# A fused attention and expert block on 8 cores: queries, bias table, patch means and sample transfers moved between queues and stages

### Which function is being tuned?

```python
def conv_attention(x):                        # x: 4 x 128 x 56 x 56, after group norm
    q = conv1x1(x, Wq, bq)
    o = gelu(bn(dwconv(dwconv(dwconv(q, dw1, 2), dw2, 2), dw3, 2)))   # 49 features, one per window
    off = tanh(conv1x1(o, off_w)) * ranges * 2.0                      # 784 offsets for each window
    samp = bilinear_gather(x, grid + off)                             # 128 x 49 windows x 784 samples
    k, v = conv1x1(samp, Wk, bk), conv1x1(samp, Wv, bv)
    attn = softmax(einsum('bwqc,bwcs->bwqs', window(q) * C**-0.5, k) + posembed[..., _RI, _CI])
    return conv1x1(unwindow(einsum('bwqs,bwcs->bwqc', attn, v)), Wp, bp)

x = x + conv_attention(_gn(x))
t = t + attention(layer_norm(t)); t = t + experts(layer_norm(t))      # t: the pixels of x as tokens
```

### Which lines change?

- The input image comes in seven pieces over two queues, the constants and taps with semaphores of their own; ScalarE instead of GpSimd makes the tap diagonals, and two dummy activations load function tables early.
- VectorE instead of GpSimd takes the rests and third parts of the query split, partly between convolutions, partly at the end; the store of the parts moves into the sampling stage, and with it the loads of the first row of queries (`stack_queries`).
- The means are written by 14 strided transfers across sets instead of 32, once all patches have landed.
- The bias table is loaded in eight pieces: the rows that the first row of windows reads by ScalarE in sampling, the others by SyncE in the first four windows.
- Samples are stored in four stores of four sets and three of two sets. The direct transfers are issued by ScalarE, but the last by SyncE right ahead of the last store.
- Two dummy products follow the last set, five the projected keys. Keys are projected two windows ahead instead of three, and the first window's stack is issued by ScalarE.

```diff
...
-FULL = NS // STORE
-LEFT_OVER = NS - FULL * STORE
+FULL = 4
+ENDS, END_STORE = 3, 2 * SET
+SLACK = FULL * STORE + ENDS * END_STORE - NS
 OFFSETS = (SETS - 1) * SET + C
-STORES = FULL + 1
+STORED = ((0, 2, 4, 5), (1, 3, 6))
...
+UNSEEN = BW - RS
...
+        self.samp = m.sb("samp", [C, self.RING, NS + SLACK])
+        self.first_queries = m.sb("q_window_stack_even", [KD, HEADS, ROWT], BF16)
+        self.q_in = [sems(f"q_window_in{i}") for i in range(2)]
...
+    def stack_queries(self, eng, d, row, stack):
+
+        for term, (qp, _) in enumerate(TERMS):
+            eng.dma_start(stack[term:KD:len(TERMS)],
+                          d["qw_parts"][qp, :, ROWT * row:ROWT * row + ROWT].rearrange("(h c) t -> c h t", c=HC)).then_inc(self.q_in[row % 2], DMA)
...
@@ in prepare
-                sp.dma_start(t[:, 0:FIRST * ROWT], d["x_win"][:, 0:FIRST * ROWT]).then_inc(x_in[0], DMA)
-                for dst, src in ((gmat, d["group_mean"]), (ident, d["identity"])):
-                    sp.dma_start(dst[:], src).then_inc(consts_in, DMA)
+                for i in range(0, WH, 2):
+                    sp.dma_start(t[:, cols_of(i)], d["x_win"][:, cols_of(i)]).then_inc(x_in[i], DMA)
+                    if i == 0:
+                        sp.dma_start(ident[:], d["identity"]).then_inc(ident_in, DMA)
+                sp.dma_start(gmat[:], d["group_mean"]).then_inc(gmat_in, DMA)
...
-                sp.wait_ge(third_part, BY_DVE)
-                sp.wait_ge(third_by_dve, WH - BY_DVE)
-                sp.dma_start(d["qw_parts"].rearrange("p c t -> c p t"), parts).then_inc(front.q_stored, DMA)
...
-                pool.wait_ge(params_in, PARAMS * DMA)
-                pool.wait_ge(consts_in, 2 * DMA)
-                for n in range(3):
-                    shape = [C, TAPS, C]
-                    pool.tensor_tensor(diagonals[:, n], ident[:].unsqueeze(1).to_broadcast(shape),
-                                       taps[:, n].unsqueeze(2).to_broadcast(shape), ALU.mult).then_inc(diag_ok, 1)
-                for i in range(WH):
-                    cols = slice(i * ROWT, (i + 1) * ROWT)
-                    pool.wait_ge(first_part, i + 1)
-                    pool.tensor_tensor(q_win[:, cols], q_win[:, cols], parts[:, 0, cols], ALU.subtract).then_inc(rest_ok, 1)
-                    if 0 < i <= BY_DVE:
-                        third(pool, i - 1, third_part)
...
+                def rest(i):
+                    dve.wait_ge(first_part, i + 1)
+                    dve.tensor_tensor(q_win[:, cols_of(i)], q_win[:, cols_of(i)], parts[:, 0, cols_of(i)], ALU.subtract).then_inc(rest_ok, 1)
+
+                def third(i):
+                    dve.wait_ge(second_part, i + 1)
+                    dve.tensor_tensor(parts[:, 2, cols_of(i)], q_win[:, cols_of(i)], parts[:, 1, cols_of(i)],
+                                      ALU.subtract).then_inc(front.third_part, 1)
...
+                for i in range(EARLY):
+                    rest(i)
                 dve.wait_ge(conv_mm, 2)
                 dve.tensor_copy(c2[:, 1:, 1:], conv_ps(RS // 2, RS // 2)).then_inc(conv_out, 1)
-                for i in range(BY_DVE, WH):
-                    third(dve, i, third_by_dve)
+                for i in range(EARLY, WH):
+                    rest(i)
+                for i in range(WH):
+                    third(i)
...
-                act.dma_start(t[:, FIRST * ROWT:], d["x_win"][:, FIRST * ROWT:]).then_inc(x_in[1], DMA)
-                for dst, src in ((wq[:], d["wq_t"]), (small[:, 0:1], d["bq"]), (small[:, 1:2], d["gamma"]),
-                                 (small[:, 2:3], d["beta"]), (taps[:], d["conv_taps"])):
+                for i in range(1, WH, 2):
+                    act.dma_start(t[:, cols_of(i)], d["x_win"][:, cols_of(i)]).then_inc(x_in[i], DMA)
+                    if i == 1:
+                        act.dma_start(taps[:], d["conv_taps"]).then_inc(taps_in, DMA)
+                act.dma_start(wq[:], d["wq_t"]).then_inc(wq_in, DMA)
+                for dst, src in ((small[:, 0:1], d["bq"]), (small[:, 1:2], d["gamma"]), (small[:, 2:3], d["beta"])):
                     act.dma_start(dst, src).then_inc(params_in, DMA)
-                act.dma_start(kept.bias[:], d["bias_table"]).then_inc(kept.bias_in, DMA)
+
+                act.wait_ge(ones_set, 1)
+                act.activation(func_sets[:, 0:1], ones[:, 0:1], ACT.Sqrt)
+                act.wait_ge(ident_in, DMA)
+                act.wait_ge(taps_in, DMA)
+                for n in range(3):
+                    for tap in range(TAPS):
+                        last = act.activation(diagonals[:, n, tap], ident[:], ACT.Copy, scale=taps[:, n, tap:tap + 1])
+                    last.then_inc(diag_ok, 1)
                 act.wait_ge(dve_done, TO_VAR)
                 act.activation(std[:], var[:], ACT.Sqrt).then_inc(gn_sqrt, 1)
+
+                act.activation(func_sets[:, 1:2], ones[:, 0:1], ACT.Gelu)
...
+                def second(i):
+                    act.wait_ge(rest_ok, i + 1)
+                    act.activation(parts[:, 1, cols_of(i)], q_win[:, cols_of(i)], ACT.Copy).then_inc(second_part, 1)
+
+                for i in range(EARLY):
+                    second(i)
...
+                    second(i)
...
-                pe.wait_ge(params_in, PARAMS * DMA)
+                pe.wait_ge(wq_in, DMA)
...
@@ in Front
-        yield from ((0, slice(32 * r, 32 * r + 3 * SC), slice(0, SHOTS)) for r in range(RS // (SHOTS * SC)))
-        for s in [RS - 1, *range(0, NS, RS)]:
-            q, i = divmod(s, SET)
-            r, k, j = i // (SHOTS * SC), i // SC % SHOTS, i % SC
-            step = SC if s == RS - 1 else 3 * SC
-            first = 32 * r + j + (step if s == 0 else 0)
-            yield q, slice(first, 32 * r + j + 2 * step + 1, step), slice(k, k + 1)
-
-    def patch_count(self, i):
-
-        return DMA * (1 + sum(self.piece_of(q) == i for q, _, _ in self.beyond()))
+        for r in range(RS // (SHOTS * SC)):
+            yield slice(32 * r, 32 * r + 3 * SC), slice(0, SHOTS)
+        shot, row = self.place(RS - 1)
+        yield slice(row, row + 2 * SC + 1, SC), slice(shot, shot + 1)
+        period = SET // math.gcd(SET, RS)
+        apart = period * RS // SET * SHOTS
+        for first in range(period):
+            shot, row = self.place(RS * first)
+            last = max(self.place(s)[0] for s in range(RS * first, NS, RS * period))
+            if first == 0:
+
+                yield slice(row + 3 * SC, row + 6 * SC + 1, 3 * SC), slice(shot, shot + 1)
+                shot += apart
+            yield slice(row, row + 6 * SC + 1, 3 * SC), slice(shot, last + 1, apart)
+
+    def place(self, s):
+
+        q, i = divmod(s, SET)
+        return SHOTS * q + i // SC % SHOTS, 32 * (i // (SHOTS * SC)) + i % SC
+
+    def wait_patches(self, eng):
+
+        eng.wait_ge(self.means_in, DMA * len(list(self.beyond())))
...
     def load_means(self, sp):
 
         sp.wait_ge(self.mean_ok, 1)
-        waited = set()
-        for q, rows, shots in self.beyond():
-            i = self.piece_of(q)
-            if i not in waited:
-                sp.wait_ge(self.patch_in[i], DMA)
-                waited.add(i)
-            n, count = len(range(*rows.indices(C))), shots.stop - shots.start
-            sp.dma_start(self.patch[rows, q, shots], self.mean_rows[0:n].unsqueeze(1).to_broadcast([n, count, C])).then_inc(self.patch_in[i], DMA)
+        for i in range(self.PIECES):
+            sp.wait_ge(self.patch_in[i], DMA)
+        shots_of = self.patch[:].rearrange("p q k c -> p (q k) c")
+        for rows, shots in self.beyond():
+            n, count = len(range(C)[rows]), len(range(SETS * SHOTS)[shots])
+            sp.dma_start(shots_of[rows, shots], self.mean_rows[0:n].unsqueeze(1).to_broadcast([n, count, C])).then_inc(self.means_in, DMA)
...
@@ in sample
+        BIAS_AT = (0, 2, PER + 1)
...
+        halves = [out_sb[0].rearrange("p w s -> p (w s)")[:, 0:NW * END_STORE], out_sb[0].rearrange("p w s -> p (w s)")[:, NW * END_STORE:],
+                  out_sb[1].rearrange("p w s -> p (w s)")[:, 0:NW * END_STORE]]
+        end_sb = [half.rearrange("p (w s) -> p w s", w=NW) for half in halves]
...
-                kept.load_for_windows(sp, d)
-                for u in range(STORES):
-                    sets = min(PER * (u + 1), SETS)
+                sp.wait_ge(front.third_part, WH)
+                sp.dma_start(d["qw_parts"].rearrange("p c t -> c p t"), front.q_parts[:]).then_inc(front.q_stored, DMA)
+                sp.wait_ge(front.q_stored, DMA)
+                kept.stack_queries(sp, d, 0, kept.first_queries)
+
+                def wait_copied(sets):
+
                     sp.wait_ge(act_out, 2 * sets)
                     sp.wait_ge(dve_out, 2 * sets)
-                    count = STORE if u < FULL else LEFT_OVER
-                    sp.dma_start(kept.samp[:, 0:kept.DIRECT, STORE * u:STORE * u + count], out_sb[u % 2][:, 0:kept.DIRECT, 0:count]).then_inc(
-                        direct[u % 2], DMA)
```

(102 more changed lines are left out.)

61 lines of the change are left out of this document (28 added, 33 removed).

### Where does the old version spend its time?

One profiled execution on the slowest core, in us unless ns is written; L12 is line 12 of the kernel. 1 busy time (PEld: TensorE's weight loads), 2 busy tenths in 40 slices (PEclk: granted clock), 3 DMA queues, 4 the chain that ended last, 5 costly groups with the idle time before them and its releaser, 6 DMA issues. The chain is left out here.

```text
span 1358.2 us, 27783 instructions; the slowest of 8 cores (1347.4 to 1358.2 us)
## 1 busy us (share of the span) xinstructions
PE 1248.7 (92%) x10686; PEld 707.9 (52%) x10686; DVE 979.8 (72%) x1925; ACT 816.8 (60%) x1409; POOL 216.9 (16%) x267
## 2 busy tenths in 40 slices
PE   4399589999999999999788899999999999999999
PEld 2377357777777777777451233333333333323444
DVE  4388367877778787877347798888989788724663
ACT  3367367776667676677350266666666766777542
POOL 4222232323232232321124000000000000000000
PEclk9699689999999999999796599999999999989999
DMA  8437897676776766663044000000000000001000
GB/s 279 156 143 296 261 218 186 170 181 164 179 176 175 179 173 169 173 171 99 16 127 149 0 1 7 1 7 3 5 7 1 19 1 19 4 3 31 6 7 12
DMA packets 114694, 134.97 MB, mean 99 GB/s; under 512 B 24488, under 2 KB 112087, under 8 KB 113151
## 3 DMA queue, kind: packets, MB, share of 16 engines
q1 hardware_dynamic: 113554, 126.89, 34.3%
q10 hardware_dynamic: 1008, 6.31, 1.4%
HBM read 41.15 MB, written 24.49 MB: 48 GB/s over the span
## 5 line engine op out<-in xcount | busy, mean ns | idle before, releaser
L1660 DVE TENSOR_REDUCE maxima_of_parts<-max_ps 128x1 f32<-128x448 f32 x686 | 383.8, 617 | 51.5 <-PE max_ps L1518 44.6
L1716 ACT ACTIVATE weights<-s_ps 128x768 f32<-128x768 f32 (+1 forms) x400 | 308.9, 823 | 147.1 <-PE s_ps L1533 146.5
L1518 PE MATMUL max_ps<-k_stack,q_stack 96*128 96x448 bf16 (+1 forms) x728 | 237.1, 378 | 3.0 <-DVE maxima_of_parts L1660 2.9
L998 DVE CUSTOM_DVE_ANT_1 minus_logits<-logits_ps,bias_table 128x784 f32<-128x784 f32 x196 | 189.4, 967 | 36.4 <-PE logits_ps L874 36.4
L1103 ACT ACTIVATE probs<-minus_logits,minus_max 128x784 f32<-128x784 f32 x196 | 185.2, 945 | 49.4 <-DVE minus_max L998 49.4
L1533 PE MATMUL s_ps<-q_stack,k_stack 99*128 99x384 bf16 (+1 forms) x800 | 197.8, 334 | 6.6 <-ACT weights L1716 5.7
L764 DVE COPY probs_turned<-turned_ps 128x512 f32<-128x512 f32 x196 | 135.6, 692 | 68.5 <-PE turned_ps L898 68.5
L1546 PE MATMUL sums_ps<-weights,values 128*32 128x384 f32 (+1 forms) x1600 | 175.7, 511 | 0.7 <-ACT weights L1716 0.3
L898 PE MATMUL turned_ps<-identity_w,probs 128*128 128x128 f32 x1176 | 163.6, 275 | 1.2 <-ACT probs L1103 0.9
L1518 PEld LDWEIGHTS max_ps<-k_stack,q_stack 96*128 96x128 bf16 (+1 forms) x728 | 66.6, 97 | 170.1 <-DVE maxima_of_parts L1660 133.1
L898 PEld LDWEIGHTS turned_ps<-identity_w,probs 128*128 128x128 f32 x1176 | 133.8, 141 | 26.9 <-issue 18.3
(11 more groups left out here) (220 smaller groups left out, 1414.6 us busy)
## 6 DMA issues: line engine op xcount, KB each, us to landing
k_window_stack<-k_window_parts SPq DMA_DIRECT2D x294, 196.0 KB, 4.0
samp<-scratch_samples SPq DMA_DIRECT2D x46, 360.0 KB, 3.2
scratch_samples<-samples_sb SPq DMA_DIRECT2D x3, 3528.0 KB, 12.3
scratch_samples<-parts_then_samples SPq DMA_DIRECT2D x2, 3528.0 KB, 11.8
bias_table<-in_bias_table ACTq DMA_DIRECT2D x1, 5408.0 KB, 32.0
q_window_stack<-scratch_qw_parts SPq DMA_DIRECT2D x42, 112.0 KB, 3.6
k_stack<-w SPq DMA_DIRECT2D x42, 112.0 KB, 2.3
patch<-in_patches SPq DMA_DIRECT2D x3, 1152.0 KB
```

What stands on the lines that cost most here:

```text
L998: dve.tensor_tensor_reduce(out=logit[:, g].rearrange("p (h r c) -> p h r c", h=2, c=RS), in0=wide_bank("logits", n, g)[:, :, 0:HS].rearran ...
L1518: last = pe.matmul(bank[size * place_of:size * place_of + size, 0:ROWT], qs[u][0:KD, j, first:first + size], ks[u][0:KD, j, keys], start=T ...
L1660: dve.tensor_reduce(most[:, half, i, kc:kc + 1], bank[:, 0:ROWT], AX.X, ALU.max).then_inc(max_out, 1)
L1716: act.activation(prob[:, k % RING, :, 0:width], sps[s % 2][:, :, 0:width], ACT.Exp, scale=float(HC ** -0.5)).then_inc(weights_ok, 1)
```

### How fast was the old version?

| what | value |
|---|---|
| time, median of 3 runs | 1355.54 us (1354.84 to 1366.28) |
| the profiled execution, its own time and span | 1360.08 us, 1358.2 us |
| spans of the 8 cores | 1347.4 to 1358.2 us |
| PE, DVE, ACT, POOL busy | 92%, 72%, 60%, 16% |
| stretch before sampling, 0 to 63.3 us | PE busy 23.2 us, granted clock 0.84, DMA share 0.63 |
| sampling, 63.3 to 149.5 us | PE 81.6, DVE 67.9, ACT 58.0 us busy, clock 0.96 |
| handover, 149.5 to 172.6 us | PE 7.3 us busy, clock 0.57, DMA share 0.92 |
| start of the windows, 172.6 to 183.6 us | PE 8.6 us busy, clock 0.54, DMA share 1.09 |
| bias table, one transfer of 5408 KB on ScalarE's queue | issue 0.67 us, landing 32.0 us |
| direct transfer of samples | issue 0.60 to 0.73 us |
| store of four sets, 3528 KB | landing 11.8 to 12.3 us |
| one key-stack transfer, 196 KB | issue 0.6 us, landing 4.0 us (median) |
| reciprocal of the standard deviation | 16.28 us |

### What was predicted before the run?

Preparation, the handover to the windows and the key stacks in the windows were taken to set the time where the change acts. 12 + 3.5 + 7.5 - 3.5 - 4 = 15.5 us saved, 1355.5 to 1340 us, range 1327 to 1352.

### Faster or slower?

The kernel now needs 1.1% less time.

The changed kernel took 1343.33 us (median of 4 runs, 1336.96 to 1465.98). The ratio to the kernel before is 0.9888, 95% interval 0.9858 to 0.9918, which on 1355.5 us is 15.2 us less (11.1 to 19.2).

The account below looks back on a forecast made before the run.

Parts of the forecast that it names:

- Preparation: Before sampling: 14 mean issues and no bias table ahead of the patches let sampling start earlier, about 12 us saved.
- the end of the query splitting on VectorE, about 51: In preparation: what is left to hold sampling once the means end earlier, at about 51 us.
- The means end before the features: In preparation: with 14 issues and no bias table ahead of the patches, mean transfers should be issued before features are ready.
- Direct transfer: Handover from sampling to windows: the last direct transfer, behind a smaller store, should save about 3.5 us.
- To the second window: Handover: loading queries earlier and sharing key issues over two queues should save about 7.5 us by the second window.
- Sampling: Sampling stage: ScalarE gets ten issues of about 0.65 us, of which 3.5 us is taken to be felt as loss.
- the ten issues on ScalarE: In sampling: ten added issues of about 0.65 us each on ScalarE, 3.5 us of them felt.
- Late key stacks: Windows, keys two ahead instead of three: about 1.3 us spare for the stack; 4 us lost where it lands late.
- The strongest rival: Windows: key stack 1 us late in each of 47, 47 us instead of 4, giving 1383 us; no separate chance given.

### Why was the prediction right in its time and wrong in several of its sizes?

The main cause of the outcome is the start of sampling: 41.0 us instead of 63.3 on the slowest cores (41.0 instead of 58.2 as the median of the cores), out of a gain of 23.4 us in their spans (19.9 in the median) and 15.2 us by the ratio of the timed runs. Three changes are behind it: 14 mean transfers instead of 32, no bias table in flight while the patches load, and the query split off GpSimd. With the 32 mean transfers put back alone sampling began at 52.0, with the whole bias table loaded at the start at 56.3, with the rests of the query split back on GpSimd at 48.0, and the middle core's span was 10, 10 and 7 us longer. The three shifts add up to 33 us where the whole moved 17 in the median, so the parts can't be added. The move off GpSimd, made alone in the kernel before, left the start at 58.4 and the time at 1355.6 us, as the means ended later than the features. And with the bias table back the 14 transfers, which wait for the last patch, began at 43 to 46 us, where the 32 of the kernel before began at 32 to 40. The smaller parts of the change in preparation (the image in seven pieces, the tap diagonals on ScalarE, the early function tables) were not put back alone; the query product starts at 15.6 us instead of 19.9 with them.

- **Preparation, forecast 12 us less.** The direction and the two named causes, fewer mean transfers and no bias table ahead of the patches, were right. The size was 22.3 us on the profiled cores and 17.2 in the median. The step that failed is "the end of the query splitting on VectorE, about 51"; it ended at 39.5. The working of this 51 is not given, but it comes out to within 1 us if old durations are put behind the new start of the convolution at 24.0: 14.5 us of products on VectorE and 5.9 us of TensorE's second convolution, with copies, rests and third parts as measured. The two took 5.9 and 3.7, which is 10.8 of the 11.5 us. The products were slow only because GpSimd worked beside them. They took 1219 ns in the median against 444 once GpSimd was idle, and 11.4 us in all instead of 5.9 when only the rests went back to GpSimd. The Trainium skill, page "SBUF — State Buffer", section "Who interferes with whom", states that a VectorE instruction with two inputs in SBUF and a GpSimd instruction that reads SBUF contend, and that the ports they share are an exclusive lock. By that rule the trace agrees: the products have two such inputs, and each slow one is about as long as a GpSimd subtraction of the time (1.18 us). TensorE's convolution was slow because TensorE had idled 9.4 us for those products, and its granted clock was 0.55; it was 0.56 again after 6.3 us of idling, with the rests back on GpSimd.
- **The means end before the features.** This failed in order: they ended at 40.2 us, the features were ready at 37.7. The chain of issues still binds on the profiled core; on four of the eight cores the split on VectorE (39.5 on the profiled core) ends later.
- **The spread of the cores.** The forecast read one core. In the profiled execution before, the cores began sampling between 55.7 and 63.3 us, after it within 1.5 us. That is why the profiled core gained 22.3 us there and the median core 17.2. How much of the spread belongs to the kernel stays open: with the query split moved in the kernel before, and the bias table still at the start, the cores began within 2.7 us.
- **Direct transfer, forecast 3.5 us less.** Right: from its issue to the key projection it was 3.44 us instead of 6.66, 3.2 less.
- **To the second window, forecast 7.5 us less.** From the key projection to the second window's first logits it was 17.6 us instead of 27.4, 9.7 less. Of this 5.7 came before the first logits; 4.2 of them are the earlier issue of the first key stack, which had stood behind the query loads on SyncE's queue. The other 4.0 are the first window, and at most 1.7 of them belong to its higher clock: it took 8.6 us at 0.59 of the clock without the dummy products and 6.9 at full clock. The earlier queries and the second issuing queue were not tested apart.
- **Sampling, forecast 3.5 us more.** It was 4.2 (3.8 in the median). Four of the ten issues on ScalarE, to which the forecast put it down, are not the reason: without them (the whole bias table at the start) sampling took 90.7 us to the last store's issue in the median of the cores, against 90.9 with them. The trace points to the direct transfers. Now beside the stores on the other queue, those of 216 KB landed after 13.3 to 17.9 us instead of 2.8, and one late landing held up a buffer for 2.9 us. No run put them back on the queue of the stores, so this is read from the trace and not shown. The rest, 0.5 to 0.9 us in each four sets, was not separated.
- **Late key stacks, forecast 4 us more.** Right in kind, 6.7 us in size on the profiled core (5.5 in the median of the cores, summed over the five steps from the first window to the sixth), and all within these windows, where bias pieces and first queries crowd the transfers. With three windows ahead, or without the bias pieces, these five steps took at most 1.8 us more than the 45.7 us of before. The strongest rival, 1 us in each of 47 windows, did not occur: behind the fifth of these steps the loads of samples stay 24.2 us ahead of those before, to the last window.

On the profiled cores the sum is 22.3 - 4.2 + 3.2 + 9.7 - 6.7 = 24.3 us, and 23.4 remained at the end, against the forecast 15.5. So the terms were too small on the gaining side by more than on the losing side. That the ratio gives 15.2 us, nearly the forecast, is luck: two of the three compared runs took 1337.0 and 1338.8 us, and in the third, of 1347.9 us, the slowest core needed 1345.8 and the middle core only 1333.9. The interval of the ratio, 0.8% to 1.4% less, does not decide whether the kernel is faster by over 1%.

### What carries over to other kernels?

Before costing a step from its old duration, ask which engine worked beside it: a VectorE product that showed 1.2 us was a 0.44 us product beside a busy GpSimd. Ask the same of what waited for it: TensorE's next convolution took 5.9 us instead of 3.7, as its clock had fallen in the wait. When several chains end at one barrier, write down the end of each; removing the latest alone gains only to the next, and removing an earlier one alone gains nothing, here features 11 us earlier in the median for 0.1% of time, with an interval that reaches none. For a metric of the slowest core look at the same milestone on all cores and in more than one execution: the profiled cores differed by 23.4 us, the middle ones by 19.9 there and by 18.5 against other runs.

### What did the runs show that was not expected?

- A small transfer put on another queue beside a large one lost its speed: 216 KB landed in 2.8 us ahead of a 3528 KB store on the same queue and in 13.3 us beside it, when the store took 12.9.
- TensorE idled 6.3 us and then ran 18 convolution products at a granted clock of 0.56, in 5.8 us; after 0.8 us of idling the same products ran at 1.00, in 3.7 us.
- The 5.4 MB bias table at the start of eight cores delayed the mean transfers, which wait for the last patch, to 43 to 46 us on all of them, from 28 to 30 without it: some 16 us for a table that the changed kernel needs only in the windows, from about 146 us.
- TensorE at 0.59 of the clock for a whole window cost 1.7 us in a step that waits for other engines between its products: its busy time rose from 5.1 to 7.9 us and the step from 6.9 to 8.6.
